# Three-deep transposes, four table entries a read, a split weight load and a moved block of scatters in a two-layer transformer kernel

**Trace summary.** The page is one execution under the profiler, slowest core; times in us unless marked ns, Lnnn a source line. Parts: engine busy times, 40 slices in busy tenths (PEclk is TensorE's granted clock), DMA queues, the critical chain, the costliest instruction groups (busy, mean ns, idle before and its releaser), DMA issues.

```text
span 987.1 us, 18440 instructions
## 1 busy us (share of the span) xinstructions
PE 727.7 (74%) x5879; PEld 424.1 (43%) x5880; DVE 642.4 (65%) x1379; ACT 441.0 (45%) x593; POOL 395.9 (40%) x511
## 2 busy tenths in 40 slices
PE   4789998999899898285777788602655646399992
PEld 2322232223223222144677777501324223399992
DVE  7899999999999997542455543225575663244442
ACT  3578886787688686011233333201010110255550
POOL 5010002542252255472233333277674463355552
PEclk9889999999999999599899999955755657599996
DMA  4589999999998001517544444321111111133335
GB/s 148 179 259 299 299 299 387 306 310 298 310 318 282 1 34 49 122 50 279 145 120 120 119 127 130 86 53 51 51 52 38 33 50 34 49 40 46 54 48 142
DMA packets 81324, 143.53 MB, mean 145 GB/s; under 512 B 10496, under 2 KB 75360, under 8 KB 79472
## 3 DMA queue, kind: packets, MB, share of 16 engines
q1 hardware_dynamic: 55584, 118.07, 39.8%
q0 software_dynamic: 12784, 17.40, 7.7%
q10 hardware_dynamic: 12864, 6.89, 2.4%
HBM read 117.13 MB, written 101.34 MB: 221 GB/s over the span
## 4 chain that ended last, share of the span: by engine, by line
PE 54%; DVE 20%; POOL 8%; issue 8%; DMA 4%; ACT 3%; SPq 1%; POOLq 1%; DVEq 0%
PE PS L576 11%; PE PS L883 7%; PE PS L561 7%; PE PS L551 6%; PE PS L711 5%; DVE PS L1435 5%; PE PS L713 3%; PE PS L893 3%; POOL GB L1201 3%; DVE XQ L1511 3%; POOL slots_scratch L1166 2%; DMA XP<-slots_scratch 2%; PE PS L699 2%; POOL slots_scratch L1219 1%; ACT PB L988 1%
## 5 line engine op out<-in xcount | busy, mean ns | idle before, releaser
L1435 DVE TENSOR_SCALAR PS<-PS 128x1024 f32<-128x1024 f32 x256 | 301.7, 1227 | 11.8 <-PE PS L551 8.1
L988 ACT ACTIVATE PB<-PS 128x1024 f32<-128x1024 f32 x256 | 262.1, 1025 | 72.3 <-PE PS L561 63.2
L576 PE MATMUL PS<-PB,VS 128*32 128x256 f32 x2048 | 165.4, 395 | 0.6 <-ACT PB L988 0.5
L1166 POOL DMA_INDIRECT slots_scratch<-XN,slot x96 | 93.6, 975 | 59.8 <-ACT PB L988 38.7
L561 PE MATMUL PS<-QM,KP 64*128 64x512 bf16 x512 | 101.4, 393 | 14.7 <-DVE PS L1435 14.6
L1188 POOL COPY WQ<-W0GU 128x192 f32 x160 | 59.8, 375 | 126.2 <-PE PS L713 97.4
L1201 POOL DMA_INDIRECT GB<-y_scratch,slotc x96 | 91.6, 954 | 36.4 <-issue 28.6
L551 PE MATMUL PS<-QS,KP 64*128 64x512 bf16 x512 | 100.2, 388 | 4.5 <-ACT QM L962 2.0
L1511 DVE COPY XQ<-PS 128x256 f32<-128x256 f32 x80 | 34.0, 425 | 98.5 <-PE PS L699 98.5
L711 PE MATMUL PS<-XQ,WQ 128*96 128x128 f32 x320 | 65.9, 288 | 31.2 <-DVE XQ L1511 23.4
L1244 POOL DMA_INDIRECT sums_scratch<-YO,XG x39 | 60.8, 1558 | 60.4 <-DVE YO L1757 58.7
(11 more groups left out here) (271 smaller groups left out, 1155.2 us busy)
## 6 DMA issues: line engine op xcount, KB each, us to landing
y_scratch<-YP SPq DMA_DIRECT2D x80, 128.0 KB, 1.9
slots_scratch<-slots_scratch SPq DMA_DIRECT2D x1, 8768.0 KB, 35.2
W0GU<-in_w0gu SPq DMA_DIRECT2D x1, 6144.0 KB, 121.7
XP<-slots_scratch ACTq DMA_DIRECT2D x80, 64.0 KB, 2.0
XP<-slots_scratch SPq DMA_DIRECT2D x80, 64.0 KB, 1.9
W1GU<-in_w1gu SPq DMA_DIRECT2D x1, 4096.0 KB, 13.3
W0D<-in_w0d SPq DMA_DIRECT2D x1, 3072.0 KB, 16.7
XG<-slots_scratch SPq DMA_DIRECT2D x39, 68.5 KB, 2.0
```

What stands on the lines that cost most here:

```text
L576: last = mm(PS[32 * j:32 * j + 32, at + q.start:at + q.stop], VS[:, n, g * HG + j, :], PB[u // 2 % 3][:, 2 * (j % 2) + j // 2, q], start=( ...
L988: A(PB[u // 2 % 3][:, 2 * hp:2 * hp + 2, :], pair_banks(u).rearrange("p (j q) -> p j q", j=2), ACT.Exp).then_inc(sem("exp_done"), 1)
L1166: gp.indirect_dma_start(slots0_dram.rearrange("b p d -> (b p) d"), bass.IndirectOffsetOnAxis(ap=slot0[:, t, k:k + 1], axis=0), XN[:, t, 0: ...
L1435: TS_(pair_banks(u), pair_banks(u), 4.0, 0.0, ALU.mult, ALU.max).then_inc(sem("relu_done"), 1)
```

**Starting point.**

| | us |
|---|---|
| median of three runs (lowest to highest) | 988.55 (987.81 to 989.38) |
| the profiled execution | 988.95 |
| its span, first to last instruction | 987.1 |

**Computes.**

```python
x = x + _L0_attn_ref(_layernorm(x), ...)   # attention, 8 heads, leaky-relu scores, softmax
x = x + _L0_ffn_ref(_layernorm(x), ...)    # 64 experts, 6 of them per token, and a shared expert
x = x + _L1_attn_ref(_layernorm(x), ...)   # table lookup: out = sum(g * w) per token, then @ W_out
x = x + _L1_ffn_ref(_layernorm(x), ...)    # 8 experts, 2 of them per token

# the experts of layer 0 (all tokens times all experts in the reference)
scores = jax.nn.sigmoid(x @ gate_w)
_, topk_idx = jax.lax.top_k(scores + gate_bias[None, :], 6)
...
    h = jax.nn.silu(x @ g) * (x @ u)        # g, u: 128 x 96
    return (acc + h @ d * m[:, None], None)  # d: 96 x 128, m: the token's weight for this expert
```

**Change tried.** Five edits:

1. The table's order. `jno` becomes 2p + h, so that even tiles and odd tiles lie in a row of their own, and the four numbers of pairs i to i + 3 stand side by side. A helper `numbers` reads four of them into four registers with one read, and without the bounds check that each single read brought along. SP, ACT, PE and POOL call it in every fourth pair: SP and ACT one read each, PE and POOL two.
2. A third `XQ` buffer (it lies in `TQ`, which is free by then), and transposes three pairs ahead in place of two: PE's order becomes gates(i + 1), turned(i + 3), down(i), and DVE's HP(i), XQ(i + 3), matching.
3. ACT issues `odd_in(i + 6)` ahead of `pair_out(i - 1)` in place of behind it.
4. `W1GU` and `W1D` are loaded by expert: 8 pieces of 512 KB and 256 KB, issued by SP in pairs 1, 5, ..., 29, ahead of `pair_in(i + 6)`. The waits for them count 32 for each expert.
5. POOL's order at the end of stage 4: block 0 is scattered ahead of the two norm scales, and block 2 ahead of the last one.

```diff
-    c["jno"] = p[:, None] + P * np.arange(2)[None, :]
+    c["jno"] = 2 * p[:, None] + np.arange(2)[None, :]
...
-        XQ = [sb(f"XQ{i}", [P, 2 * P], f32, experts) for i in range(2)]
+        XQ = [sb(f"XQ{i}", [P, 2 * P], f32, experts) for i in range(2)] + [TQ[:, 0:2 * P]]
...
+        def numbers(engine, row, side, i, n, top):
+
+            at = (2 * row + side) * P + i
+            return nc.values_load_multi_w_load_instructions(
+                table[0:1, at:at + n], engines=(engine,), min_val=0, max_val=top,
+                skip_runtime_bounds_check_because="DVE bounds every number of the table to the blocks and experts there are")[1]
...
             def pair_in(i):
+                nonlocal blocks
+                if i % 4 == 0:
+                    blocks = numbers(mybir.EngineType.SP, 1, 0, i, 4, BLOCKS0)
                 if i >= NXP:
                     sp.wait_ge(sem("pair_turned"), i - NXP + 1)
-                block = sp.value_load(table[0:1, 2 * P + 2 * i:2 * P + 2 * i + 1], min_val=0, max_val=BLOCKS0)
-                sp.dma_start(XP[i % NXP][:, 0, :], slots0_dram[ds(block, 1)].squeeze(0)).then_inc(
+                sp.dma_start(XP[i % NXP][:, 0, :], slots0_dram[ds(blocks[i % 4], 1)].squeeze(0)).then_inc(
                     sem(f"xp_loaded{i % NXP}"), 16)
...
             for i in range(NXP):
                 pair_in(i)
-            load(W1GU[:, :, :], a["w1gu"], "w1_loaded")
-            load(W1D[:, :, :, :], a["w1d"], "w1_loaded")
             for i in range(PAIRS0):
+                if i % 4 == 1 and i < 4 * E1:
+                    load(W1GU[:, i // 4, :], a["w1gu"][:, i // 4, :], "w1_loaded")
+                    load(W1D[:, i // 4, :, :], a["w1d"][:, i // 4, :, :], "w1_loaded")
...
             pair_turned(1)
+            pair_turned(2)
             pair_gates(0)
             for i in range(PAIRS0):
-                experts = pair_experts(i)
+                if i % 4 == 0:
+                    experts = [numbers(mybir.EngineType.PE, 0, k, i, 4, E0 - 1) for k in range(2)]
                 if i + 1 < PAIRS0:
                     pair_gates(i + 1)
-                if i + 2 < PAIRS0:
-                    pair_turned(i + 2)
-                pair_down(i, experts)
+                if i + 3 < PAIRS0:
+                    pair_turned(i + 3)
+                pair_down(i, [experts[k][i % 4] for k in range(2)])
...
+                if i + NXP < PAIRS0:
+                    odd_in(i + NXP)
                 if i >= 1:
                     pair_out(i - 1)
-                if i + NXP < PAIRS0:
-                    odd_in(i + NXP)
...
             for j in range(2 * PAIRS0):
-                expert = pool.value_load(table[0:1, j:j + 1], min_val=0, max_val=E0 - 1)
+                if j % 8 == 0:
+                    experts = [numbers(mybir.EngineType.Pool, 0, k, j // 2, 4, E0 - 1) for k in range(2)]
...
+            pool.wait_ge(sem("padded"), 48)
+            chunk_dispatch(0)
             chunk_scale(2 * NC - 3, "moments3", NC - 2)
             chunk_scale(2 * NC - 2, "moments2", NC - 1)
-            pool.wait_ge(sem("padded"), 48)
-            chunk_dispatch(0)
             chunk_dispatch(1)
+            chunk_dispatch(2)
             chunk_scale(2 * NC - 1, "moments3", NC - 1)
-            chunk_dispatch(2)
             chunk_dispatch(3)
...
                 dve.wait_ge(sem("pair_turned"), i + 1)
-                if i >= 2:
-                    dve.wait_ge(sem("pair_gates"), i - 1)
-                v.tensor_copy(XQ[i % 2][:, :], PS[:, (i % 2) * BANK:(i % 2) * BANK + 2 * P]).then_inc(sem("xq_ready"), 1)
+                if i >= 3:
+                    dve.wait_ge(sem("pair_gates"), i - 2)
+                v.tensor_copy(XQ[i % 3][:, :], PS[:, (i % 2) * BANK:(i % 2) * BANK + 2 * P]).then_inc(sem("xq_ready"), 1)
```

More of the change, by code:

```diff
@@ L387, in _ @@
             load(W0D[:, :, :], a["w0d"], "w0d_loaded")
+            blocks = ()
             def pair_in(i):
+                nonlocal blocks
+                if i % 4 == 0:
+                    blocks = numbers(mybir.EngineType.SP, 1, 0, i, 4, BLOCKS0)
                 if i >= NXP:
                     sp.wait_ge(sem("pair_turned"), i - NXP + 1)
-                block = sp.value_load(table[0:1, 2 * P + 2 * i:2 * P + 2 * i + 1], min_val=0, max_val=BLOCKS0)
-                sp.dma_start(XP[i % NXP][:, 0, :], slots0_dram[ds(block, 1)].squeeze(0)).then_inc(
+                sp.dma_start(XP[i % NXP][:, 0, :], slots0_dram[ds(blocks[i % 4], 1)].squeeze(0)).then_inc(
                     sem(f"xp_loaded{i % NXP}"), 16)
@@ L710, in pair_gates @@
                     w = WQ[(2 * i + k) % 4]
-                    mm(PS[0:H0, (2 + i % 2) * BANK + k * P:(2 + i % 2) * BANK + (k + 1) * P], w[:, 0:H0], XQ[i % 2][:, x],
+                    mm(PS[0:H0, (2 + i % 2) * BANK + k * P:(2 + i % 2) * BANK + (k + 1) * P], w[:, 0:H0], XQ[i % 3][:, x],
                        start=True, stop=True)
-                    last = mm(PS[0:H0, (4 + i % 2) * BANK + k * P:(4 + i % 2) * BANK + (k + 1) * P], w[:, H0:2 * H0], XQ[i % 2][:, x],
+                    last = mm(PS[0:H0, (4 + i % 2) * BANK + k * P:(4 + i % 2) * BANK + (k + 1) * P], w[:, H0:2 * H0], XQ[i % 3][:, x],
                               start=True, stop=True)
                 last.then_inc(sem("pair_gates"), 1)
-            def pair_experts(i):
-                return [pe.value_load(table[0:1, 2 * i + k:2 * i + k + 1], min_val=0, max_val=E0 - 1) for k in range(2)]
             def pair_down(i, experts):
@@ L895, in down1 @@
                 last.then_inc(sem("y_done"), 1)
-            pe.wait_ge(sem("w1_loaded"), 32)
+            pe.wait_ge(sem("w1_loaded"), 32 * E1)
             pe.wait_ge(sem("experts_known"), 1)
@@ L1014, in pair_out @@
                     "p (k d) -> p k d", d=P)).then_inc(sem("yp_ready"), 1)
+            blocks = ()
             def odd_in(i):
+                nonlocal blocks
+                if i % 4 == 0:
+                    blocks = numbers(mybir.EngineType.Activation, 1, 1, i, 4, BLOCKS0)
                 if i >= NXP:
                     act.wait_ge(sem("pair_turned"), i - NXP + 1)
-                block = act.value_load(table[0:1, 2 * P + 2 * i + 1:2 * P + 2 * i + 2], min_val=0, max_val=BLOCKS0)
-                act.dma_start(XP[i % NXP][:, 1, :], slots0_dram[ds(block, 1)].squeeze(0)).then_inc(
+                act.dma_start(XP[i % NXP][:, 1, :], slots0_dram[ds(blocks[i % 4], 1)].squeeze(0)).then_inc(
                     sem(f"xp_loaded{i % NXP}"), 16)
@@ L1085, in weights_placed @@
                 nc.scalar.copy(WB[j % 2][:, :], W1GU[:, ds(expert, 1), :].squeeze(1)).then_inc(sem("w_placed"), 1)
-            act.wait_ge(sem("w1_loaded"), 32)
+            act.wait_ge(sem("w1_loaded"), 32 * E1)
             act.wait_ge(sem("experts_known"), 1)
@@ L1184, in _ @@
             for j in range(2 * PAIRS0):
-                expert = pool.value_load(table[0:1, j:j + 1], min_val=0, max_val=E0 - 1)
+                if j % 8 == 0:
+                    experts = [numbers(mybir.EngineType.Pool, 0, k, j // 2, 4, E0 - 1) for k in range(2)]
                 if j >= 4:
                     pool.wait_ge(sem("pair_gates"), j // 2 - 1)
-                gp.tensor_copy(WQ[j % 4][:, :], W0GU[:, ds(expert, 1), :].squeeze(1)).then_inc(sem("wq_ready"), 1)
+                gp.tensor_copy(WQ[j % 4][:, :], W0GU[:, ds(experts[j % 2][j // 2 % 4], 1), :].squeeze(1)).then_inc(
+                    sem("wq_ready"), 1)
             for i in range(NYP):
@@ L1544, in _ @@
             pair_turned_out(1)
+            pair_turned_out(2)
             for i in range(PAIRS0):
@@ L1550, in _ @@
                    ALU.mult).then_inc(sem("pair_hidden"), 1)
-                if i + 2 < PAIRS0:
-                    pair_turned_out(i + 2)
+                if i + 3 < PAIRS0:
+                    pair_turned_out(i + 3)
                 if 2 <= i < 2 + MATCHES:
```

**After the run.** The edit saved 4.5% of the run time.

| | before | after |
|---|---|---|
| median, us (lowest to highest, 8 runs each, same chip) | 989.27 (986.83 to 992.34) | 944.44 (943.21 to 945.46) |
| after / before, 95% interval | | 0.9548 (0.9533 to 0.9562) |
| profiled execution / its span, us | 988.95 / 987.1 | 945.86 / 944.1 |
| PE, DVE, POOL busy, share of the span | 74%, 65%, 40% | 76%, 68%, 41% |
| first start of the gates, us | 450.7 | 451.2 |

The start of the first gather moved by 43.2 us, and the end of the span by 43.0, so all of the gain is in the tile stage. Behind it nothing was won or lost. Lines of the new kernel: reads L331, transposes L711, gates L723 and L725, `down` L735, DVE's copy L1527 (the third buffer shows as `TQ`), HP L1566, POOL's copy of the weights L1203.

A forecast was written before the change was run, and what follows sets the result against it. It took a loop through DVE's copy, PE's table reads and one hole to bound the tile stage: floor 122 + matching 2 + reads 13 + weights 2 = 139 us in place of 182, hence 945.5 us, range 931 to 968.

The forecast's parts named there:

- Two loops and a hole: Tile stage: a 2.06 us loop through DVE's copy, 1.5 us of PE reads a pair, and a 9.8 us wait for XP.
- The floor: Tile stage: 14 PE records a pair, 0.11 us apart, make 1.54 us a step, 122 us for 79 steps.
- Matching, 2 us: Tile stage: DVE's matching delays HP, so down is 0.06 us late once in two of 53 steps, 2 us.
- Four entries a read, 13 us: PE's table reads at 0.5 us each leave 0.8 us open in 13 steps with matching, 0.4 in 7 without: 13 us.
- Rival (a): PE's table reads cost by the entry, 0.9 to 1.2 us each: total 961 to 973 us, chance 0.12.
- The weights in pieces, 2 us: Tile stage: the 9.8 us hole goes; XP queued behind each of 8 weight pieces costs 0.25 us, 2 us in all.
- Rival (b): Tile stage: weight pieces stall PE by 1.5 us or more each, 12 us in place of 2: 956 us, chance 0.13.
- ACT's order, 0: Tile stage: ACT's earlier issue of the odd tile fills a wait for down, so it changes nothing: 0 us.
- Scatters, 0: End of stage 4: POOL's block 3 starts when its slots come, so moving scatters gains 0, at most 0.3 us.
- The releaser: Tile stage: PE's pause of 0.3 to 1 us ahead of every fourth gates would show as released by "issue".
- (c): Tile stage: the step stays at 2.06 us because something the reads hid comes next: 972 us, chance 0.06.
- (d): Tile stage: PE's clock drops to 1.2 GHz, 3.08 us a step: slower, 1050 us, chance 0.03.

The follow-up runs named there:

- e1: Changed kernel with two XQ buffers and transposes two pairs ahead again: 954.77 us, ratio to before 0.9626.
- e2: Changed kernel with PE alone reading single table entries with their bounds check, as before: 978.46 us, ratio to before 0.9867.
- e3: Changed kernel with W1GU and W1D loaded in one transfer each again, behind the first six tiles: 956.95 us, ratio to before 0.9652.
- e11: Changed kernel with PE's reads ahead of the wait for HP, 32 thinner weight pieces behind pair_in, and matching ahead of DVE's copy: 934.57 us, ratio to before 0.9445.
- e6: Changed kernel with all 53 matching steps moved behind the tile loop: 939.39 us, ratio to before 0.9505, tile stage 133.5 us.
- e5: Changed kernel with PE alone reading single table entries, without the bounds check: 954.42 us, ratio to before 0.9647.
- e8: Changed kernel with the second layer's weights in 32 pieces, issued behind pair_in: 940.85 us, ratio to before 0.9520.
- e7: Changed kernel with PE's two reads for the next four pairs moved ahead of the wait for HP: 938.89 us, ratio to before 0.9488.
- e10: Changed kernel with DVE's matching ahead of the copy of XQ in place of behind it: 941.84 us, ratio to before 0.9517.
- e12: Changed kernel with ACT issuing the odd tile behind the copy to YP, as before: 948.32 us, ratio to before 0.9562.
- e4: Changed kernel with POOL's scatter order at the end of stage 4 as before: 944.37 us, ratio to before 0.9535.
- e9: Changed kernel with the edits of e7 and e8 together: 935.60 us, ratio to before 0.9448.

**Why the prediction was right, and where it was not.**

**The bound.** Two loops and a hole are there, and both cures were needed: undoing either alone lengthens the stage (e1 by 9.4 us, e2 by 33.2), and the hole comes back with e3. But only one of the two loops set the step before. I had read the gates at 628.62 as released by DVE's copy; the second check had ended 0.17 us ahead of them, 0.14 later than the copy, and in nearly all other steps too the check was the last. The copy's loop is 1.85 us by itself, not 2.06, and e1 was expected 11 us too slow for that. The forecast did not hang on this reading, since it was added up from the floor.

**The floor** of 1.54 us a step was right: 36 of after's 79 steps take 1.60 us or less and 66 of e11's, whose mean is 1.59.

**Matching, 2 us.** Right in size: three steps without a read take 4.86 us with matching in after and 4.67 in e6, where neither waits for `XP`, 0.19 x 13 = 2.5 us. With the reads it was worth 5.3 us (e6).

**Four entries a read, 13 us.** The term came out near 12 (13 x 0.79 and 6 x 0.22 us by the steps), but from sizes that were off in opposite ways, so that the sum fits is in part luck. The reads are 0.33 us and not 0.5, nearer to the end that I had named as the lower. What I had called dispatch (0.25 us) is larger and lies around the reads: at 496 us it is 1.20 us from `down` to the gates, and the two reads take 0.79 of them, so 0.41 are left. With matching the open part was 0.79 us where 0.8 was forecast, without it 0.22 where 0.4 was. The prediction hadn't told the reads from the checks; of the 33.2 us that e2 adds, the checks make up 25.9 and the number of reads 7.3 (e2, e5). Rival (a), reads priced by the entry, is excluded by 333 against 306 ns. The Trainium skill, page "DMA: Bandwidth & Descriptors", section "Latency and other measured facts", puts the floor of a table read at about 600 ns; no median here is near it, and the measurement decides.

**The weights in pieces, 2 us.** The size fits: behind the first gates the matmul records waited 1.7 us for `XP` in after, and e8, which takes most of these waits away, has a stage 2.1 us shorter (its time alone does not tell it from after). The sign that I gave, waits of the transposes for `XP` under 4 us in sum, held with 2.3 us of the matmul records and 3.5 of the weight loads. It stayed cheap because the pauses of the reads gave the transfers time; without them (e6, e7, e10) the matmul records wait 4.4, 6.3 and 6.0 us. Rival (b), 12 us, did not come in any of them.

**ACT's order, 0.** Not settled (e12). **Scatters, 0.** Right (e4).

**The releaser.** The pause was to be released by "issue"; the rows name POOL's copy. e7 shows that it was the reads.

**Rivals (c) and (d)** did not come in after: steps of 1.54 us, clock 1.00 through the stage. In e10 the clock of (d) did fall, for some 10 us in three pieces.

**What to carry to other kernels.**

Registers that a short loop reads from a table are cheap to batch and expensive to check: look at the sequencer's own records, drop the check where the data are bounded anyway, and place the read ahead of a semaphore wait, not behind it. A pause on one engine can give time to a transfer: before taking it away, ask what will be late next. Split a large prefetch; with thinner pieces behind the transfer that is wanted next, the waits went almost to nothing here (e8, e9). When two things end close together ahead of an instruction, look up both ends, the sequencer's too, before naming one the bound.

**What had not been expected of the hardware.**

Four entries into four registers take 27 ns more than one. A check of a value takes some 0.33 us of the sequencer, as much as the read itself, though its records show 0.17. And PE's clock fell to 1.2 GHz in the middle of the stage in e10, behind waits of its matmul records of 1.59 us at 486.88 and 1.74 at 517.41. In e7 the longest such waits were 1.38 us at 485.03 and 1.41 at 514.47, and the granted clock was 1.00 over 479 to 493 and 507 to 521. These runs don't tell what decides between the two.
